# Attention scores on 64 rows in pairs of heads, and a new order of the matmuls in a step

**Profiler page.** How to read it: one execution, slowest core, us unless ns; L and a number is a source line. 1 busy time by engine, 2 the same in 40 slices (tenths; PEclk the granted TensorE clock), 3 DMA queues, 4 the chain that set the end, 5 groups by cost and what they waited for, 6 DMA issues and landing times.

```text
span 1156.6 us, 22208 instructions
## 1 busy us (share of the span) xinstructions
PE 1019.5 (88%) x6855; PEld 376.6 (33%) x6949; DVE 848.4 (73%) x1212; ACT 761.3 (66%) x1539; POOL 189.2 (16%) x424
## 2 busy tenths in 40 slices
PE   2776999998999999987985689999999989999888
PEld 1551232322232223223654322323222323222246
DVE  7888967895788778854578888778768866885153
ACT  2851777776777677776457247777767767777752
POOL 4430111201020102012023210102011101121000
PEclk9875999999999999999898769999999999999999
DMA  3120001100111020000002201021011110200001
GB/s 96 29 65 20 19 20 38 38 23 18 38 38 28 12 56 20 1 2 1 1 1 56 56 1 29 11 56 29 22 29 39 28 30 20 56 2 1 1 1 37
DMA packets 36555, 30.84 MB, mean 27 GB/s; under 512 B 4960, under 2 KB 36320, under 8 KB 36448
## 3 DMA queue, kind: packets, MB, share of 16 engines
q1 hardware_dynamic: 35632, 29.31, 9.6%
q10 hardware_dynamic: 816, 0.08, 0.1%
HBM read 2.76 MB, written 1.05 MB: 3 GB/s over the span
## 4 chain that ended last, share of the span: by engine, by line
PE 71%; DVE 14%; ACT 7%; issue 6%; DMA 1%; SPq 0%; DVEq 0%; ACTq 0%; POOLq 0%; POOL 0%
PE ps L585 22%; PE ps L598 22%; PE ps L558 13%; DVE max_parts L719 9%; PE ps L562 5%; ACT work L828 4%; PE ps L1055 3%; PE ps L1065 2%; PE ps L679 2%; PE ps L663 1%; PE ps L609 1%; DVE x_norm L349 1%; PE ps L1007 1%; ACT q_and_k_all L851 1%; DVE ln_var L328 1%
## 5 line engine op out<-in xcount | busy, mean ns | idle before, releaser
L828 ACT ACTIVATE work<-ps 128x512 f32<-128x512 f32 (+3 forms) x1280 | 628.2, 536 | 277.8 <-PE ps L585 216.0
L719 DVE TENSOR_REDUCE max_parts<-ps 128x2 f32<-128x1024 f32 (+3 forms) x640 | 656.4, 1059 | 174.2 <-PE ps L562 133.5
L585 PE MATMUL ps<-q_group,k_group 128*128 128x512 bf16 (+3 forms) x1186 | 380.6, 356 | 23.8 <-issue 12.4
L598 PE MATMUL ps<-work,v_group 128*32 128x512 f32 (+3 forms) x2560 | 304.8, 548 | 4.6 <-ACT work L828 2.3
L558 PE MATMUL ps<-q_and_k_group_max 32*128 32x512 bf16 (+3 forms) x1280 | 236.2, 368 | 52.1 <-DVE max_parts L719 41.7
L585 PEld LDWEIGHTS ps<-q_group,k_group 128*128 128x128 bf16 x1280 | 108.1, 98 | 348.9 <-ACT work L828 210.5
L937 POOL TENSOR_SCALAR_AFFINE_SELECT work<-work 128x512 f32<-128x512 f32 x128 | 82.1, 642 | 439.9 <-ACT work L828 439.5
L558 PEld LDWEIGHTS ps<-q_and_k_group_max 32*128 32x128 bf16 x1280 | 60.3, 91 | 214.5 <-issue 103.6
L562 PE MATMUL ps<-causal_b,ident_b 128*128 128x128 bf16 x512 | 75.0, 230 | 0.0
L598 PEld LDWEIGHTS ps<-work,v_group 128*32 128x32 f32 x2560 | 50.6, 108 | 70.8 <-ACT work L828 32.3
L679 PE MATMUL ps<-ident_b,work 128*128 128x128 bf16 x512 | 42.9, 261 | 15.4 <-ACT work L894 15.4
(11 more groups left out here) (129 smaller groups left out, 584.0 us busy)
## 6 DMA issues: line engine op xcount, KB each, us to landing
q_and_k_group_max<-q_and_k_all SPq DMA_DIRECT2D x128, 64.0 KB, 2.0
k_group<-q_and_k_all SPq DMA_DIRECT2D x64, 128.0 KB, 2.4
q_group<-q_and_k_all SPq DMA_DIRECT2D x32, 256.0 KB, 2.5
q_group<-neg_max_rows SPq DMA_DIRECT2D x128, 3.0 KB
x_res<-in_L_attn_x SPq DMA_DIRECT2D x4, 256.0 KB, 5.3
out_x<-x_res SPq DMA_DIRECT2D x4, 256.0 KB, 2.3
w_t<-in_L_ffn_w SPq DMA_DIRECT2D x2, 256.0 KB, 5.8
w_qkv_sb<-in_L_attn_w_qkv SPq DMA_DIRECT2D x1, 192.0 KB, 4.7
```

The costliest lines, as they stand in the source:

```text
L585: pe.matmul(PS[:, turning_bank(s, "exp", j), 0:BLK - q0], K2[:, j, kt * P:(kt + 1) * P], Q2[:, j // 2, BLK * b + q0:BLK * (b + 1)], start= ...
L598: last = pe.matmul(PS[VW * j:VW * (j + 1), O_BANK, q0:BLK], VG[:, kt, j, :], PR[:, (4 * s + j) % NSLOT, 0:BLK - q0], start=(kt == 0), stop ...
L719: dve.tensor_reduce(MX[:, c, q, 2 * pair:2 * pair + 2], PS[:, S_BANKS + 2 * pair:S_BANKS + 2 * pair + 2, 0:w], AX.X, ALU.max)\
L828: act.activation(PR[:, e % NSLOT, 0:BLK - q0], PS[:, turning_bank(s, "exp", j), 0:BLK - q0], ACT.Exp, scale=SCALE).then_inc(e_done, 1)
```

**Starting point.**

| What | Value |
|---|---|
| Time, median of 3 | 1158.53 us (1154.94 to 1159.24) |
| Profiled execution, span | 1156.6 us |
| TensorE matmuls busy | 1019.5 us (88%) |
| VectorE busy | 848.4 us (73%) |
| ScalarE busy | 761.3 us (66%) |
| Scores (L585) busy | 380.6 us |
| Products (L598) busy | 304.8 us |
| Maxima (L558) busy | 236.2 us |
| TensorE in the chain that ended last | 71% |
| Mean granted TensorE clock | 0.947 |

**Reference program.**

```python
x = x + attn0(layernorm(x)); x = x + ffn0(layernorm(x))
x = x + attn1(layernorm(x)); x = x + ffn1(layernorm(x))

# attention: q, k, v are (16 heads, 2048, 8); q and k are rotated
scores = einsum('bhqd,bhkd->bhqk', q, k) / sqrt(8)
scores = where(causal, scores, -inf)
out = einsum('bhqk,bhkd->bhqd', softmax(scores), v)
out = out.transpose(0, 2, 1, 3).reshape(b, n, d) @ w_o
```

**Change tried.** Each score contracts over its head's own 64 rows instead of all 128. In a step all four maxima come first, then the four scores, then the product of two steps before. Before, the order was score 0, maxima 0 and 1, score 1, product, score 2, maxima 2 and 3, score 3.

```diff
                     wait_for(pe, *bank_free(g, s, "exp", j, prev))
-                    pe.matmul(PS[:, turning_bank(s, "exp", j), 0:BLK - q0], K2[:, j, kt * P:(kt + 1) * P],
-                              Q2[:, j // 2, BLK * b + q0:BLK * (b + 1)], start=True, stop=True).then_inc(e_full, 1)
+                    rows = slice(ROWS * (j % 2), ROWS * (j % 2 + 1))
+                    pe.matmul(PS[:, turning_bank(s, "exp", j), 0:BLK - q0], K2[rows, j, kt * P:(kt + 1) * P],
+                              Q2[rows, j // 2, BLK * b + q0:BLK * (b + 1)], start=True, stop=True).then_inc(e_full, 1)
...
                 def step(g, s, prev, nxt):
                     at = beside(g, s, nxt)
-                    scores(g, s, 0, prev)
                     if at:
-                        maxima(*at, (0,))
-                    scores(g, s, 1, prev)
+                        maxima(*at)
+                    for j in range(HG):
+                        scores(g, s, j, prev)
                     if s >= LAG:
                         product(g, s - LAG)
                     elif prev is not None:
                         product(prev, STEPS + s - LAG)
-                    scores(g, s, 2, prev)
-                    if at:
-                        maxima(*at, (1,))
-                    scores(g, s, 3, prev)
```

**After the run.** New time over old: 1.182, so slower.

The changed kernel took 1372.74 us (median of 4, 1358.84 to 1382.57) against 1157.42 us of the kernel before: a ratio of 1.182, 95% interval 1.1759 to 1.1881. (The ratio compares means and leaves out the execution at 1382.57 us, the one that was over 1.5% above the fastest.) The prediction was 1188 us, slower, in a range of 1150 to 1230. The side was right, the size was not: +215 us where about +30 was forecast.

What follows compares the result with a forecast made beforehand. TensorE was taken to set the full-width attention step; in the new order two waiting loops, through ScalarE and VectorE, alternate. Over 320 steps they add some 30 us, giving 1188 us, range 1150 to 1230.

Steps and rivals of the forecast that it cites:

- The step that paired scores save TensorE time and that three banks take it back: Full-width attention steps: paired scores save over 0.6 us, but the fourth waits for the first exponential: 2.86 us a step.
- The loop through VectorE: Attention: the second maxima pair waits for the reduction before: 0.44 us to start, 2.35 of reductions, 0.2 back, 2.99 us.
- its alternation with the scores' loop: Full-width attention steps alternate between loops of 2.86 and 2.99 us, giving 2.92 us, 0.1 more than 2.82.
- the scores' loop: Full-width attention: fourth score 1.2 us behind the first, then 0.32 for it, 1.00 product, 0.34 maxima: 2.86 us.
- The size of the order's cost: Over 320 steps: about half at +0.1 us, a fifth at +0.2, rest near zero or slightly up: some 30 us.
- those with narrow exponentials: Attention steps where VectorE was kept full at 2.32 us; alternation gives about 2.5, +0.2 for a fifth of 320.
- The upside, 1135 us by quicker releases: Full attention steps take 2.7 us if releases beat 0.2 us and maxima's wait overlaps product: about 1135 us; faster 0.16.

**Why the prediction was wrong.**

**The main cause is TensorE's clock, and it is missing from the prediction altogether.** The sum took a score at 0.32 us and a product at 1.00 us, as they last at 2.4 GHz, and put a change of the clock at nothing. The whole change took 215 us more than before (1372.74 against 1157.42 us). The new order with scores on all 128 rows took 76 us more, with the clock unchanged at 0.945. The other 138 us (1372.74 - 1234.69) come with the 64 rows, at a mean clock of 0.806. At the full clock the 64 rows cost next to nothing on top of the order: 205 steps of attention ran at it in both kernels, and took 588.4 us against 581.2, which over 320 steps makes 11 us. The other 113 steps of the two traces, in which the clock of the whole change was at 1.2 GHz all or part of the time, are 120 us longer. Eight such steps took 36.69 us where the same eight take 24.98 with the order alone.

**What brings the clock down is scoring on half of the rows; pauses alone don't.** With the new order alone TensorE paused 13% of a stretch of 100 us and kept 1.00. With the 64 rows alone, in the old order and with no new pause, the clock was 0.66 to 0.83 and the time 1267 to 1505 us. With 64 rows and no score of one step beside the next step's TensorE worked without a pause for 200 us at 0.50, and the kernel took 1722.73 us. That 64 rows in place of 128 lower the clock is shown, in the old order and in the new.

**Why they do stays open.** Extra matmuls on 64 rows, done in vain in the pause of the whole change, brought its clock back to 0.927 and its time to 1264.22 us, 109 less. That suggests that narrow matmuls help to hold the clock too, only less than full ones. Whether the work done in a microsecond orders the kernels isn't settled. At the low clock the same eight steps take 39.7 us in the kernel without that overlap, 37.5 with the 64 rows alone and 36.7 in the whole change, in the order of their mean clocks (0.573, 0.740, 0.806). At the full clock, in 25 steps near the ends of the layers, the order is the other way: the kernel with the lowest clock does the same matmuls as the whole change in 55.8 us instead of 62.2. With two of the four heads on 64 rows the clock was 0.916 to 0.932 and the time 1197.23 us, and 23 of the 31 us of its profiled run were lost at the full clock. No run tells the rows as such from something that goes with them.

The page "TensorE: Matmul & The Clock Gate" of the Trainium skill, in "What's actually happening", says that the ratio is set by "how busy the PE has been recently". If busy means that a matmul is running, the traces disagree: 100% busy, and 0.50. The same page, under "A second HAM failure mode: psum-queue depth-cycling", tells of a kernel in which frequent short pauses between groups of matmuls, as banks are cycled, make the clock swing. The run with the order alone has short pauses at three banks in turn, 87% busy, and its clock stayed at 1.00 there, so such pauses alone didn't do it here.

**The step that paired scores save TensorE time and that three banks take it back: right.** The prediction said that the fourth score starts about 1.2 us behind the first, because it waits for the first exponential. It starts 1.08 us behind, on 64 rows and on 128 alike: 0.42 us to the exponential's start, 0.52 for it and 0.14 to the matmul that it released. That is why pairing bought nothing in the new order, though in the old one it shortened steps at the full clock by 0.8%.

**The loop through VectorE and its alternation with the scores' loop: right in kind, too long in both terms.** The prediction put the scores' loop at 2.86 us and VectorE's at 2.99, so that a full-width step would last 2.92. In the trace of the whole change, at the full clock, full-width steps alternate: the first scores start at 899.76, 902.60, 905.32 and 908.15, which is 2.84, 2.72 and 2.83 us. Their mean is 2.80, no more than the 2.82 of before. VectorE's loop goes from the maxima at 902.16 through reductions that end at 904.95 to the next maxima at 904.99, 2.83 us: the 0.2 us that the prediction gave a release was 0.04 there.

**The size of the order's cost, said to be some 30 us: too small by more than half.** It measured 76 us, 69 of them in attention. The prediction put it on full-width steps and on those with narrow exponentials, and left the rest near zero. The 82 full-width steps without the causal mask cost 7 us. The 106 steps whose maxima carry the mask cost 42: one of them lasts 3.37 instead of 2.99 us, which fits the new order, since the mask's matmuls no longer stand in the wait between the first and the fourth score but in line with it. The steps with narrow exponentials, some of them with the mask, cost 0.14 us each over 80, where 0.2 over a fifth of the 320 was forecast. Another 14 us came from 44 steps with full-width scores beside a narrow product, whose cause is not traced.

**The upside, 1135 us by quicker releases:** the releases were quicker, and it didn't help, as neither the masked steps nor the clock were in it.

**What to carry to other kernels.**

When a change makes a matmul use fewer rows of the array, look up the granted clock before any busy time is counted: a kernel that keeps TensorE full at 2.4 GHz can drop to 1.2 GHz by doing the same matmuls without their zero rows; here it took up to 49% longer. Zero padding that costs no time may be worth its keep. And before matmuls of one kind are put together, ask what their output banks wait for: with three banks for four outputs, the other work between the first and the fourth is what hides the reader. Take out that work and the wait is bare: here the order alone cost 76 us.

**What the runs showed of the hardware that was not expected.**

- Without a break in TensorE's work for 200 us, the granted clock stayed at 0.50; 13% of pauses, with 128 rows in each score, left it at 1.00.
- The same program, with scores on 64 rows in the old order, took between 1267 and 1505 us, by how long the clock stayed low. The same matmuls without the overlap from one step to the next took 1721.5 to 1723.16 us: low all through, and so hardly any scatter.
- Two of four scores on 64 rows cost 3.6%, most of it at the full clock; all four without that overlap cost 48.6%, nearly all of it by the clock.
- A score on 128 rows and the next one on 64 took 0.71 us together, two on 128 rows 0.59: mixing the two made each full-width step 0.10 us longer.
- Doing two of 64 rows' matmuls in vain in each step made a kernel 8% faster (1372.74 to 1264.22 us).
